# Two neighbouring PSUM banks filled as one unit, and one maximum, one exponential and one copy over both

## The chip, the cores and the metric

The kernel runs on one core of one Trainium2 chip. The metric is device time in microseconds; the lower the better. The engines are named as in the profile: PE is TensorE, DVE is VectorE, ACT is ScalarE, POOL is GpSimd, and SP is the queue that issues most of the transfers.

## What is computed

Input is x of 16 sequences of 512 tokens with 256 features. Three layers follow one another, each adding to x:

```python
x = x + 0.5 * ffn(layernorm(x), ...)
x = x + attn(layernorm(x), ...)
x = x + 0.5 * ffn(layernorm(x), ...)
```

The attention has 16 heads of 16 features. The first eight are causal, the last eight look only ahead, and each has a linear bias by distance:

```python
scores = einsum('bhqd,bhkd->bhqk', q, k) * (1.0 / sqrt(hd)) + bias[None]
out = einsum('bhqk,bhkd->bhqd', softmax(scores), v)
```

The feed-forward layer has two shared experts, and 16 routed experts of which each token takes its best two, weighted by their probabilities:

```python
out = einsum('tnm,nmd->td', silu(gs) * us, wd_s)
h = silu(g) * u * comb[:, :, None]
out = out + einsum('tem,emd->td', h, wd_r)
```

All of it is float32.

## The kernel before

Work is cut into named pieces, and for every piece the function `schedule` states, with `part(at, engine, cost, piece, needs, takes)`, an engine, a wished time `at`, a cost in planned microseconds, what must be done first, and which buffers it takes. `Plan.run` then lays the pieces out: it steps through planned time, and gives each free engine the ready piece with the smallest `at` whose buffers can be had. What comes out is a fixed order of pieces for each of the five engines, and a home for each buffer. `build` writes each engine's instructions in that order, with semaphore waits where one engine needs another. So a change of a cost or of the rule for buffers changes the order everywhere behind it.

PSUM has eight banks of 128 partitions by 512 float32. A piece that needs a bank names a use, and `BANKS` limits how many banks a use may hold at once: four for `row`, four for `score`, one for `out`, three for `fill` (everything else), and six for `wide` (everything else in the stages where no attention runs). Before the change every bank is taken singly: `place` gives the bank that has been free the longest, and a pair is simply two calls that return any two banks. On TensorE, `take` waits until the old tenant of the bank was read (`max_done`, `exp_done`, `ty_out` and so on).

The attention goes over 16 batches and, in each, over four groups of four heads (`b`, `g`). One group has ten units (`u`) of 128 x 512 scores, which are worked in five pairs (`v`), since two heads sit in the lower and in the upper 64 rows of TensorE:

- `rows` (TensorE, L1164, with a mask product L1180): the scores of two units, only for their maxima, into two `row` banks. VectorE then takes the maxima from each bank, in `maximum` (L1584): one reduction over 512 columns for units 0 to 3 (L1599), two over 384 and 128 columns for units 4 to 7 (L1599), and one over 2 x 256 columns for units 8 and 9 (L1593).
- `shift` (VectorE) and `shift out` (TensorE L1186, ACT L1378 and its transfer, L1383) put the negated maxima into rows of `q_stack` through a DMA.
- `scores` (TensorE, L1201): the same scores transposed, with the maxima taken off, into two `score` banks. ScalarE takes the exponential of each bank into `p_buf` (L1357).
- `mask` (POOL, L1804) zeroes one side of the diagonal blocks once a set of two or four units is there, and `values` (TensorE, L1221) multiplies by v into the `out` bank.

The routed experts work in 203 tiles of 256 sorted tokens, in five groups of batches: `tile transpose` (L1096), `tile hidden` (L1109) and `tile out` (L1121). The last writes two halves of 128 tokens x 256 features into two banks, and ScalarE copies each half (L1327). The first such stage and the last run without attention; the others are spread between attention pieces.

The lines on which the change rests are these:

```python
takes = [bank("row", piece, (piece, "DVE")) for piece in two]                      # 470
takes=[bank("score", score, (score, "ACT")) for score in two], lag=0.3)            # 485
bank(fill, ("ty", l, g, j, t), (made, "ACT")) for t in range(2)], lag=0.3)         # 380
two = [take(("row", b, g, u), max_done, b, g, u) for u in both_u]                  # 1157
act.activation(p_of(u), psum("score", *of)[:, :], ACT.Exp).then_inc(...)           # 1357
```

Of the kernel before, what the change touches and what calls it, by code (L numbers as in the profile page):

```python
# [5 lines left out]
F32 = mybir.dt.float32  # L6
# [4 lines left out]
ALU = mybir.AluOpType  # L11
# [93 lines left out]
BANKS = {"row": 4, "score": 4, "out": 1, "fill": 3, "wide": 6}  # L105
# [47 lines left out]
class Plan:  # L153
# [18 lines left out]
    def homes(self, kind):  # L172
        if kind.startswith("bank/"):
            return list(range(8))
        return list(range(self.size.get(kind, 1)))

    def run(self):
# [14 lines left out]
        def place(kind, got):  # L192

            if kind.startswith("bank/"):
# [3 lines left out]
                if len(mine) + sum(what == kind for _, what, _, _ in got) >= self.limit(use):  # L198
                    return None
                best = None  # L200
                for i in range(8):
                    old = tenant.get(("bank", i))
                    if any(home == ("bank", i) for home, _, _, _ in got):
                        continue
# [9 lines left out]
        while True:  # L214
            for n in NAMES:
# [25 lines left out]
                for home, what, who, freed in got:  # L241
                    old = tenant.get(home)
# [33 lines left out]
def schedule():  # L276
# [7 lines left out]
    def bank(use, key, *freed):  # L284
        return "bank/" + use, key, freed

# [70 lines left out]
    def tile(at, l, g, j, pace=1.0):  # L357
# [22 lines left out]
            bank(fill, ("ty", l, g, j, t), (made, "ACT")) for t in range(2)], lag=0.3)  # L380
        if many_tiles(l, g):

            part(at + 1.0 * pace, "ACT", 1.5, made, (made, "PE"),
                 takes=[("t_y", ("t_y", l, g, j), [(made, "ACT landed")])], lag=3.5)
        else:
            part(at + 1.0 * pace, "ACT", 0.8, made, (made, "PE"),
# [76 lines left out]
    for b in range(B):  # L463
        t = start + 16 * b
        for g in range(NG):
            at = t + 4 * g
            stacks = [(("qk put", b, g // 2, w), "SP") for w in range(2)]
            for v in range(PAIRS):
                rows, two = ("rows", b, g, v), [("row", b, g, u) for u in (2 * v, 2 * v + 1)]
                takes = [bank("row", piece, (piece, "DVE")) for piece in two]  # L470
# [6 lines left out]
            part(at + 3.7, "DVE", 0.45, shift, (("row", b, g, UNITS - 1), "DVE"))  # L477
# [3 lines left out]
            for v in range(PAIRS):  # L481
                scores, two = ("scores", b, g, v), [("score", b, g, u) for u in (2 * v, 2 * v + 1)]
                s = at + 4.9 + 0.76 * v
                part(s, "PE", 0.4, scores, (out, "ACT"),
                     takes=[bank("score", score, (score, "ACT")) for score in two], lag=0.3)
                for score in two:
                    u, c = score[3], set_of(score[3])
                    takes = [(f"p{c}", ("p", b, g, c), [(("values", b, g, c), "PE")])] if u == SETS[c][0] else []
                    part(s, "ACT", 0.6, score, (scores, "PE"), takes=takes)
            for c, (u0, u1) in enumerate(SETS):  # L490
                mask, values = ("mask", b, g, c), ("values", b, g, c)
                s = at + 4.9 + 0.38 * (u1 - 1)
                part(s + 0.2, "POOL", (0.65, 1.25, 0.65)[c], mask, *[(("score", b, g, u), "ACT") for u in range(u0, u1)])
# [67 lines left out]
def build(nc, book, plan, a, out):  # L561
    ctx = ExitStack()
    with ctx:
# [8 lines left out]
        bank = [ctx.enter_context(nc.psum_tensor(f"bank{i}", [P, 512], F32)) for i in range(8)]  # L572

        def psum(*key):
            return bank[plan.bank[key]]

# [246 lines left out]
        def _(sp):  # L823
# [16 lines left out]
            def do(name, *of):  # L840
# [70 lines left out]
                elif name == "tile put":  # L911
                    l, g, j = of
                    sp.wait_ge(*ty_out.at(*of, 1))
# [71 lines left out]
        def _(pe):  # L985
            tenant = {}

            def take(key, freed, *freed_key):
# [6 lines left out]
                return bank[i]  # L995

# [19 lines left out]
            def do(piece, name, *of):  # L1016
# [96 lines left out]
                elif name == "tile out":  # L1113
# [4 lines left out]
                    halves = [take(("ty", *of, t), ty_out, *of, t) for t in range(2)]  # L1118
# [32 lines left out]
                elif name == "rows":  # L1151
# [5 lines left out]
                    two = [take(("row", b, g, u), max_done, b, g, u) for u in both_u]  # L1157
# [31 lines left out]
                elif name == "scores":  # L1189
# [4 lines left out]
                    two = [take(("score", b, g, u), exp_done, b, g, u) for u in both_u]  # L1194
# [49 lines left out]
        def _(act):  # L1244
            def do(name, *of):
# [74 lines left out]
                elif name == "tile out":  # L1320
# [5 lines left out]
                    for t in range(2):  # L1326
                        act.activation(t_y[i][:, t, :], psum("ty", *of, t)[:, 0:D], ACT.Copy  # L1327
                                       ).then_inc(*ty_out.step(*of, t))
                    if many_tiles(l, g):
                        act.wait_ge(*ty_out.at(*of, 1))  # L1330
# [20 lines left out]
                elif name == "score":  # L1351
                    b, g, u = of
                    c = set_of(u)
                    act.wait_ge(*score_full.at(b, g, u // 2))
                    if u == SETS[c][0] and before["p", b, g, c]:
                        act.wait_ge(*o_full.at(*before["p", b, g, c][1:]))
                    act.activation(p_of(u), psum("score", *of)[:, :], ACT.Exp).then_inc(*exp_done.step(*of))  # L1357
# [58 lines left out]
        def _(dve):  # L1416
# [167 lines left out]
            def maximum(b, g, u):  # L1584
                dve.wait_ge(*row_full.at(b, g, u // 2))
                if u == 0 and before["pair", b, g]:
                    dve.wait_ge(*shift_step.at(*before["pair", b, g][1:], 1))
                src = psum("row", b, g, u)
                tiles = unit_tiles(g, u)
                largest = row_max[g % 2][:, :].rearrange("p (a j t) -> p a t j", a=2, t=NT)  # L1590
                if set_of(u) == 2:
                    hh, r = tiles[0]
                    ins = dve.tensor_reduce(largest[:, hh % 2, row_tile(g, hh, r), :],  # L1593
                                            src[:, :].rearrange("p (h s) -> p h s", h=2), X, ALU.max)
# [288 lines left out]
```

## Time and profile before

| | us |
|---|---|
| median of 3 runs | 2088.07 |
| lowest and highest | 2083.07, 2090.01 |
| the profiled execution | 2089.49 |
| its span in the trace | 2087.7 |
| TensorE busy | 1645.8 |
| VectorE busy | 1366.6 |
| ScalarE busy | 982.8 |
| GpSimd busy | 875.6 |
| mean granted TensorE clock | 0.88 of full speed |

Busy time of an engine is the sum over its instructions; the rest of the span it is idle. The chain that ended last is followed back from the last instruction, at each step to whatever released it. Only what stands on it sets the end of this one execution, though work close behind it takes over when something on it gets shorter. The attention runs from about 397 us to 1867 us of the span; before lie the shared experts of the first batches and the first stage of tiles, behind it the last stage of tiles.

### The profile page before, as it was taken

How to read it: one execution, taken by the hardware profiler on the slowest of the kernel's cores; microseconds unless marked ns; L12 is line 12 of the kernel's file. 1: busy time of each engine (PE TensorE's matmuls, PEld its weight loads, DVE VectorE, ACT ScalarE, POOL GpSimd, SP SyncE). 2: the span in 40 equal slices, each digit the busy share in tenths (PEclk: the TensorE clock that was granted, in tenths of full speed). 3: DMA queues.
4: the chain of work that ended last, by engine and by line, in shares of the span. 5: the costliest groups of instructions: out<-in, count | busy, mean ns of one | idle time of the engine just before them, and what ended most of it. 6: DMA issues, size and time to landing. Idle time of an engine off the chain costs nothing.

```text
span 2087.7 us, 40412 instructions
## 1 busy us (share of the span) xinstructions
PE 1645.8 (79%) x13132; PEld 1138.1 (55%) x13132; DVE 1366.6 (65%) x3721; ACT 982.8 (47%) x2205; POOL 875.6 (42%) x935
## 2 busy tenths in 40 slices
PE   2768995687889898987877989899787678798571
PEld 2656764554557565654544657566455435565450
DVE  4784555687856575677878777676678866654342
ACT  2334552253455555544544555555544245464240
POOL 1652346473433331354534353343426646031544
PEclk8888997798999999977988989999888789899795
DMA  7368963645887878546459786676736876866995
GB/s 214 127 207 245 294 206 113 122 118 118 210 233 211 241 198 222 160 118 134 93 112 237 164 233 178 173 200 146 182 68 154 241 222 176 219 209 195 311 380 165
DMA packets 303685, 393.91 MB, mean 189 GB/s; under 512 B 38476, under 2 KB 220108, under 8 KB 303452
## 3 DMA queue, kind: packets, MB, share of 16 engines
q1 hardware_dynamic: 236376, 268.08, 49.2%
q0 software_dynamic: 24576, 67.14, 10.7%
q10 hardware_dynamic: 42528, 56.11, 8.6%
q8 instruction: 110, 1.80, 0.4%
q14 instruction: 95, 0.78, 0.1%
HBM read 188.84 MB, written 155.39 MB: 165 GB/s over the span
## 4 chain that ended last, share of the span: by engine, by line
PE 37%; DMA 20%; DVE 17%; issue 8%; POOL 7%; SPq 6%; ACT 4%; ACTq 1%; POOLq 0%; DVEq 0%
PE bank L1109 5%; PE bank L999 4%; PE bank L1221 4%; DMA q_stack<-shift_t 4%; PE bank L1000 3%; PE bank L1001 3%; PE bank L1121 3%; PE bank L1201 3%; DMA den<-o_store 3%; PE bank L1234 2%; POOL sorted_x L1752 2%; DVE row_max L1599 2%; PE bank L1164 2%; PE bank L1096 2%; DVE den L1698 2%
## 5 line engine op out<-in xcount | busy, mean ns | idle before, releaser
L1357 ACT ACTIVATE p_buf<-bank 128x512 f32<-128x512 f32 x640 | 346.3, 603 | 186.8 <-PE bank L1201 147.7
L1599 DVE TENSOR_REDUCE row_max<-bank 128x1 f32<-128x512 f32 (+2 forms) x768 | 343.2, 502 | 80.2 <-PE bank L1180 79.3
L1804 POOL TENSOR_SCALAR_AFFINE_SELECT p_buf<-p_buf 128x512 f32<-128x512 f32 x256 | 161.0, 644 | 494.0 <-ACT p_buf L1357 493.4
L1752 POOL DMA_INDIRECT sorted_x<-xn,position x224 | 221.4, 989 | 91.5 <-issue 52.4
L1201 PE MATMUL bank<-q_stack,k_stack 52*128 52x512 f32 (+3 forms) x1024 | 170.7, 402 | 92.6 <-DMA q_stack<-shift_t 53.8
L1775 POOL DMA_INDIRECT y_tok<-sorted_y,position x192 | 185.5, 966 | 133.1 <-DVE x_att L1668 52.9
L1221 PE MATMUL bank<-p_buf,v_rows 128*32 128x512 f32 (+3 forms) x2048 | 198.5, 490 | 29.2 <-POOL p_buf L1804 28.7
L1327 ACT ACTIVATE t_y<-bank 128x256 f32<-128x256 f32 x406 | 133.6, 383 | 156.1 <-PE bank L1121 127.4
L1164 PE MATMUL bank<-k_stack,q_stack 50*128 50x512 f32 (+3 forms) x1024 | 169.0, 394 | 41.0 <-issue 14.0
L1652 DVE SCALAR_TENSOR_TENSOR t_g<-t_th,bank 128x128 f32<-128x128 f32 x203 | 57.1, 281 | 202.4 <-ACT t_th L1318 199.4
L1201 PEld LDWEIGHTS bank<-q_stack,k_stack 52*128 52x128 f32 x1024 | 94.0, 210 | 163.6 <-DMA q_stack<-shift_t 64.3
L1109 PE MATMUL bank<-t_xt,t_w 128*64 128x128 f32 x2192 | 159.8, 292 | 18.7 <-DMA t_w<-expert_w 16.2
L1312 ACT ACTIVATE t_xt<-bank 128x512 f32<-128x512 f32 x203 | 119.4, 600 | 91.7 <-PE bank L1096 83.8
L1782 POOL TENSOR_TENSOR hs_buf<-h_buf,hs_buf 128x512 fp32r<-128x512 f32 x64 | 82.1, 1283 | 186.3 <-ACT hs_buf L1282 185.4
L1109 PEld LDWEIGHTS bank<-t_xt,t_w 128*64 128x64 f32 x2192 | 126.2, 144 | 56.3 <-issue 31.4
L1164 PEld LDWEIGHTS bank<-k_stack,q_stack 50*128 50x128 f32 x1024 | 94.3, 202 | 95.3 <-issue 60.5
L1698 DVE RECIPROCAL den<-den 128x128 f32<-128x128 f32 x128 | 110.3, 913 | 23.3 <-DMA den<-o_store 23.3
L1318 ACT ACTIVATE t_th<-bank 128x128 f32<-128x128 f32 x203 | 57.0, 281 | 143.1 <-PE bank L1109 104.9
L1121 PE MATMUL bank<-t_w,t_h 64*128 64x256 f32 x548 | 100.6, 446 | 18.8 <-DVE t_h L1655 15.7
L999 PE MATMUL bank<-w_down,hs_buf 128*128 128x256 f32 x256 | 83.0, 324 | 39.4 <-POOL hs_buf L1782 38.1
L1096 PE MATMUL bank<-c,t_x 128*128 128x128 f32 x548 | 91.5, 296 | 17.7 <-DMA t_x<-sorted_x 13.4
L1221 PEld LDWEIGHTS bank<-p_buf,v_rows 128*32 128x32 f32 x2048 | 51.3, 115 | 97.3 <-issue 52.9
(190 smaller groups left out, 3697.1 us busy)
## 6 DMA issues: line engine op xcount, KB each, us to landing
t_w<-expert_w SPq DMA_DIRECT2D x137, 256.0 KB
t_x<-sorted_x SPq DMA_DIRECT2D x137, 256.0 KB
sorted_y<-t_y SPq DMA_DIRECT2D x137, 256.0 KB
q_stack<-qk_part SPq DMA_DIRECT2D x192, 128.0 KB
k_stack<-qk_part SPq DMA_DIRECT2D x192, 128.0 KB
sorted_x<-zeros SPq DMA_DIRECT2D x69, 256.0 KB, 3.3
p_buf<-expert_w SPq DMA_DIRECT2D x66, 256.0 KB, 4.8
p_buf<-sorted_x SPq DMA_DIRECT2D x66, 256.0 KB, 4.9
```

The costliest lines, as they stand in the source:

```text
L999: pe.matmul(dst, left(0), right(0), start=first, stop=False, skip_group_check=True)
L1109: ins = pe.matmul(ps[ME * t:ME * t + ME, P * i:P * i + P], of_half, xt[:, d, P * t:P * t + P], start=(d == 0 and i == 0), stop=(d == ND - ...
L1121: ins = pe.matmul(halves[t][:, 0:D], hidden[at, :], weights[at, ND * P:ND * P + D], start=True, stop=True)
L1164: pe.matmul(ps[:, col:col + k1 - k0], q_stack[at, slot, P * qt:P * qt + P], k_stack[at, slot, k0:k1], start=(n == 0), stop=False, skip_gro ...
L1201: ins = pe.matmul(ps[:, col:col + q1 - q0], k_stack[at, slot, P * kt:P * kt + P], q_stack[at, slot, q0:q1], start=(n == 0), stop=True, ski ...
L1221: ins = pe.matmul(ps[VR * hh:VR * hh + VR, q0:q1], v_rows[b % 2][:, v0:v0 + VR], p_of(u)[:, col:col + q1 - q0], start=(r == 0), stop=(r == 2),
L1357: act.activation(p_of(u), psum("score", *of)[:, :], ACT.Exp).then_inc(*exp_done.step(*of))
L1599: ins = dve.tensor_reduce(largest[:, hh % 2, row_tile(g, hh, r), hh // 2:hh // 2 + 1], src[:, col:col + q1 - q0], X, ALU.max)
L1698: dve.reciprocal(part, part).then_inc(*den_done.step(b, m, i))
L1752: pool.indirect_dma_start(sorted_x[l, group_of(l, b)], bass.IndirectOffsetOnAxis(ap=position[:, b, k, t:t + 1], axis=0), xn[buffer][:, t, ...
L1775: pool.indirect_dma_start(y[:, k, t, :], None, sorted_y[l, g], bass.IndirectOffsetOnAxis(ap=position[:, b, k, t:t + 1], axis=0)).then_inc( ...
L1804: pool.affine_select(blocks, blocks, [[0, GH], [1 if ahead else -1, P]], ALU.is_ge, zero, base=0, channel_multiplier=-1 if ahead else 1).t ...
```

## The change

Pairs become one unit everywhere. The eight banks are declared as four tensors of two banks each; a `row` pair, a `score` pair and the two halves of a `tile out` each take one such tensor, that is, banks i and i + 1 with even i, both at once and both back at once. One reduction instruction reads both banks of a `row` pair (two instructions for v = 2 and 3, where 384 and 128 columns have different places), one exponential reads both banks of a `score` pair (1024 columns), and one copy reads both halves of a tile's result (2 x 256 columns). The pieces `row` and `score` are thus half as many, and so are their semaphore steps.

Around it: a single bank is now chosen first among those whose neighbour is in use, and only then by the longest time free. The limit of `fill` goes from 3 to 4. The planned costs follow: a pair of reductions 1.23 or 1.38 instead of two of 0.69 or 0.83, a pair of exponentials 1.06 instead of two of 0.6, a tile's copy 0.62 instead of 0.8 (and 1.3 instead of 1.5 where ScalarE issues the transfer as well).

```diff
-BANKS = {"row": 4, "score": 4, "out": 1, "fill": 3, "wide": 6}
+BANKS = {"row": 4, "score": 4, "out": 1, "fill": 4, "wide": 6}
...
+            if kind.startswith("banks/"):
+                use = kind[6:]
...
+                if len(mine) + 2 > self.limit(use):
+                    return None
+                best = None
+                for i in range(0, 8, 2):
+                    old = [tenant[home] for home in (("bank", i), ("bank", i + 1)) if home in tenant]
+                    if all(finished(freed) for _, freed in old):
+                        when = max([-1.0] + [done[key][0] for _, freed in old for key in freed])
+                        if best is None or when < best[0]:
+                            best = when, i
+                return None if best is None else ("banks", best[1])
...
                 for i in range(8):
-                    old = tenant.get(("bank", i))
...
+                    old, beside = tenant.get(("bank", i)), tenant.get(("bank", i ^ 1))
                     if old is None or finished(old[1]):
-                        when = -1.0 if old is None else max(done[key][0] for key in old[1])
+                        when = (beside is None or finished(beside[1]),
+                                -1.0 if old is None else max(done[key][0] for key in old[1]))
...
         part(at + 1.0 * pace, "PE", 0.65, made, (hidden, "DVE"), takes=[
-            bank(fill, ("ty", l, g, j, t), (made, "ACT")) for t in range(2)], lag=0.3)
+            banks(fill, ("ty", l, g, j), (made, "ACT"))], lag=0.3)
...
-                for piece in two:
-                    part(at + 0.76 * v, "DVE", 0.83 if v in (2, 3) else 0.69, piece, (rows, "PE"))
+                part(at + 0.76 * v, "DVE", 1.38 if v in (2, 3) else 1.23, row, (rows, "PE"))
...
-                for score in two:
-                    u, c = score[3], set_of(score[3])
-                    takes = [(f"p{c}", ("p", b, g, c), [(("values", b, g, c), "PE")])] if u == SETS[c][0] else []
-                    part(s, "ACT", 0.6, score, (scores, "PE"), takes=takes)
+                c = set_of(2 * v)
+                takes = [(f"p{c}", ("p", b, g, c), [(("values", b, g, c), "PE")])] if 2 * v == SETS[c][0] else []
+                part(s, "ACT", 1.06, score, (scores, "PE"), takes=takes)
...
-        bank = [ctx.enter_context(nc.psum_tensor(f"bank{i}", [P, 512], F32)) for i in range(8)]
+        two_banks = [ctx.enter_context(nc.psum_tensor(f"banks{i}", [P, 2, 512], F32)) for i in range(4)]
+        bank = [two_banks[i // 2][:, i % 2, :] for i in range(8)]
...
+            def take_two(key, freed, *freed_key):
+
+                i = plan.bank[key]
+                for old, old_key in dict.fromkeys(tenant[n] for n in (i, i + 1) if n in tenant):
+                    pe.wait_ge(*old.at(*old_key))
+                tenant[i] = tenant[i + 1] = freed, freed_key
+                return bank[i], bank[i + 1]
...
-                    act.activation(p_of(u), psum("score", *of)[:, :], ACT.Exp).then_inc(*exp_done.step(*of))
+                    act.activation(p_buf[c][:, 2 * v - u0:2 * v - u0 + 2, :], psum_two("score", *of)[:, :, :], ACT.Exp
+                                   ).then_inc(*exp_done.step(*of))
...
-                        ins = dve.tensor_reduce(largest[:, hh % 2, row_tile(g, hh, r), hh // 2:hh // 2 + 1],
-                                                src[:, col:col + q1 - q0], X, ALU.max)
-                ins.then_inc(*max_done.step(b, g, u))
+                        ins = dve.tensor_reduce(largest[:, :, row_tile(g, hh, r), hh // 2],
+                                                src[:, :, col:col + q1 - q0], X, ALU.max)
+                ins.then_inc(*max_done.step(b, g, v))
```

The order of all engines changes with it. Two places show how. The first is VectorE's stream at the reciprocals of batch 1's second pair of groups (L1698; `o_got1` is the arrival of their denominators), among the maxima of a group of batch 2. Before:

```order
L1599 TENSOR_REDUCE row_max<-bank 128x1 [waits row_full]
L1599 TENSOR_REDUCE row_max<-bank 128x1
L1698 RECIPROCAL den<-den 128x128 [waits o_got1]
L1629 SCALAR_TENSOR_TENSOR h_buf<-th_buf,bank 128x512 [waits h_lo,h_hi,tanh_done]
L1599 TENSOR_REDUCE row_max<-bank 128x1 [waits row_full]
L1599 TENSOR_REDUCE row_max<-bank 128x1
L1634 TENSOR_TENSOR h_buf<-bank,h_buf 128x512 [waits up_full,h_step]
L1599 TENSOR_REDUCE row_max<-bank 128x1 [waits row_full]
L1599 TENSOR_REDUCE row_max<-bank 128x1
L1698 RECIPROCAL den<-den 128x128 [waits o_got1] x3
```

And with the change:

```order
L1728 RECIPROCAL den<-den 128x128 [waits o_got1]
L1659 SCALAR_TENSOR_TENSOR h_buf<-th_buf,banks 128x512 [waits h_lo,h_hi,tanh_done]
L1629 TENSOR_REDUCE row_max<-banks 128x2 [waits row_full]
L1629 TENSOR_REDUCE row_max<-banks 128x2
L1664 TENSOR_TENSOR h_buf<-banks,h_buf 128x512 [waits up_full,h_step]
L1728 RECIPROCAL den<-den 128x128 [waits o_got1] x3
L1623 TENSOR_REDUCE row_max<-banks 128x4 [waits row_full]
```

Two reductions of one unit became two of both units (each now yields two maxima per partition), and the second unit's two reductions, which stood behind the multiplication into `h_buf`, are gone.

The second place is TensorE's stream around the transpose of the first group's maxima in batch 2 (L1186 before, L1214 after), while tiles of the second stage run. L1096/L1124 is `tile transpose`, L1109/L1137 `tile hidden`, L1121/L1149 `tile out`, L1164/L1192 `rows`, L1201/L1229 `scores`. A wait on `max_done`, `exp_done`, `ty_out`, `th_step`, `tx_out`, `act_lo` or `o_copied` at a first product is for its bank, except `th_step` at `tile out` and `tx_out` at `tile hidden`, which are data too. Before:

```order
L1121 MATMUL bank<-t_w,t_h 128x256 [waits th_step,exp_done]
L1121 MATMUL bank<-t_w,t_h 128x256
L1109 MATMUL bank<-t_xt,t_w 64x128 [waits tx_out,tw_in0]
L1109 MATMUL bank<-t_xt,t_w 64x128 x7
L1096 MATMUL bank<-c,t_x 128x128 [waits max_done,tx_in2]
L1096 MATMUL bank<-c,t_x 128x128 x3
L1109 MATMUL bank<-t_xt,t_w 64x128 [waits max_done,tx_out,tw_in1]
L1109 MATMUL bank<-t_xt,t_w 64x128 x7
L1186 MATMUL bank<-cbf,shift 32x128 [waits ty_out,shift_step]
L1221 MATMUL bank<-p_buf,v_rows 32x256 [waits masked]
L1221 MATMUL bank<-p_buf,v_rows 32x256 x3
L1164 MATMUL bank<-k_stack,q_stack 128x384 [waits max_done,ty_out]
```

And with the change:

```order
L1214 MATMUL banks<-cbf,shift 32x128 [waits max_done,shift_step]
L1229 MATMUL banks<-q_stack,k_stack 128x256 [waits ty_out]
L1229 MATMUL banks<-q_stack,k_stack 128x256 x3
L1192 MATMUL banks<-k_stack,q_stack 128x512 [waits exp_done]
L1192 MATMUL banks<-k_stack,q_stack 128x512
L1208 MATMUL banks<-cbf 128x128 x2
L1124 MATMUL banks<-c,t_x 128x128 [waits tx_out,tx_in0]
L1124 MATMUL banks<-c,t_x 128x128 x3
L1137 MATMUL banks<-t_xt,t_w 64x128 [waits th_step,tx_out,tw_in2]
L1137 MATMUL banks<-t_xt,t_w 64x128 x7
L1149 MATMUL banks<-t_w,t_h 128x256 [waits max_done,th_step]
L1149 MATMUL banks<-t_w,t_h 128x256
```

A pair's first product, which waited for up to two old tenants (`max_done,ty_out`), now waits for one where the pair of banks was a pair before. Behind the transpose, where `values` stood, the last `scores` of the group before now stands.

## Rows read from the trace of the kernel before

**Rows 1.** the page, busy time of each engine, share of the span, instructions

```profile
span 2087.7 us, 40412 instructions
...
PE 1645.8 (79%) x13132; PEld 1138.1 (55%) x13132; DVE 1366.6 (65%) x3721; ACT 982.8 (47%) x2205; POOL 875.6 (42%) x935
```

**Rows 2.** busy time of each engine in three stretches, with granted clock

```profile
core 0: us, PE busy (x) PEld busy (x) DVE busy (x) ACT busy (x) POOL busy (x), PEclk, DMA share, GB/s
0.00:397.00 397.00, 278.80 (x1959) 221.33 (x1960) 230.20 (x775) 155.25 (x364) 181.59 (x179) 0.86 0.64 195
397.00:1867.00 1470.00, 1239.21 (x10013) 827.87 (x10016) 1059.89 (x2714) 751.83 (x1644) 606.90 (x668) 0.89 0.69 176
1867.00:2088.00 221.00, 127.77 (x1169) 88.92 (x1161) 76.51 (x234) 75.69 (x198) 87.06 (x89) 0.81 0.80 261
```

**Rows 3.** the page, the chain that ended last, by engine

```profile
PE 37%; DMA 20%; DVE 17%; issue 8%; POOL 7%; SPq 6%; ACT 4%; ACTq 1%; POOLq 0%; DVEq 0%
```

**Rows 4.** the chain by line within 397 to 1867 us

```profile
by line: issue 6.8%; PE bank L1221 5.4%; PE bank L1109 5.0%; DMA q_stack<-shift_t 4.8%; PE bank L999 4.5%; PE bank L1201 4.2%; DMA den<-o_store 3.6%; PE bank L1000 3.5%; PE bank L1001 3.5%; DVE row_max L1599 3.3%; PE bank L1234 3.2%; PE ban
```

**Rows 5.** costliest groups, shapes apart: busy us, mean ns, idle before

```profile
L1357 ACT ACTIVATE p_buf<-bank 128x512 f32<-128x512 f32 x640 | 346.3, 603 | 186.8 <-PE bank L1201 147.7 <-issue 16.9 <-PE bank L1221 16.7
...
L1599 DVE TENSOR_REDUCE row_max<-bank 128x1 f32<-128x512 f32 x256 | 165.4, 680 | 53.3 <-PE bank L1180 52.9
...
L1599 DVE TENSOR_REDUCE row_max<-bank 128x1 f32<-128x384 f32 x256 | 139.8, 546 | 26.9 <-PE bank L1180 26.4 <-issue 0.4
L1327 ACT ACTIVATE t_y<-bank 128x256 f32<-128x256 f32 x406 | 133.6, 383 | 156.1 <-PE bank L1121 127.4 <-issue 22.0 <-DMA sorted_y<-t_y 4.1
...
L1599 DVE TENSOR_REDUCE row_max<-bank 128x1 f32<-128x128 f32 x256 | 71.2, 278 | 0.0
...
L1593 DVE TENSOR_REDUCE row_max<-bank 128x2 f32<-128x512 f32 x128 | 82.9, 681 | 25.7 <-PE bank L1180 25.1
```

**Rows 6.** VectorE in order of time: start, us, what, xcount

```profile
895.56 1.87 DVE L1599 TENSOR_REDUCE row_max<-bank 128x1 f32<-128x512 f32 x3
899.37 2.08 DVE L1599 TENSOR_REDUCE row_max<-bank 128x1 f32<-128x384 f32 x6 [1.94 <-PE bank L1180]
```

**Rows 7.** ScalarE in order of time, exponentials

```profile
1039.36 1.08 ACT L1357 ACTIVATE p_buf<-bank 128x512 f32<-128x512 f32 x2 [2.42 <-PE bank L1201]
...
1042.76 2.06 ACT L1357 ACTIVATE p_buf<-bank 128x512 f32<-128x512 f32 x4 [0.87 <-PE bank L1201]
```

**Rows 8.** ScalarE in order of time, copies of a tile's results

```profile
650.51 0.66 ACT L1327 ACTIVATE t_y<-bank 128x256 f32<-128x256 f32 x2 [0.76 <-PE bank L1121]
```

**Rows 9.** who TensorE waited for, 397 to 1867 us: total us, times, longest

```profile
PE bank L1201 <- DMA q_stack<-shift_t: 52.2, 21, 8.2
PE bank L1221 <- POOL p_buf L1804: 28.7, 25, 4.4
PE bank L1186 <- DVE shift L1691: 13.6, 9, 5.9
...
PE bank L1201 <- ACT p_buf L1357: 12.9, 23, 1.4
PE bank L1201 <- DVE row_max L1599: 12.3, 15, 2.4
...
PE bank L1164 <- DVE row_max L1599: 9.2, 16, 1.4
...
PE bank L1201 <- DVE row_max L1593: 5.4, 6, 2.4
...
PE bank L1164 <- ACT p_buf L1357: 2.9, 6, 1.0
...
PE bank L1164 <- DVE row_max L1593: 2.7, 3, 1.3
```

**Rows 10.** who the other engines waited for, same stretch

```profile
POOL p_buf L1804 <- ACT p_buf L1357: 482.0, 104, 38.1
ACT p_buf L1357 <- PE bank L1201: 147.5, 94, 7.6
...
ACT shift_t L1378 <- PE bank L1186: 56.8, 24, 6.9
...
DVE row_max L1599 <- PE bank L1180: 79.3, 66, 7.1
```

More of the change, by code:

```diff
@@ L197, in place @@
                 mine[:] = [freed for freed in mine if not finished(freed)]
-                if len(mine) + sum(what == kind for _, what, _, _ in got) >= self.limit(use):
+                if len(mine) >= self.limit(use):
                     return None
@@ L241, in run @@
                 for home, what, who, freed in got:
+                    if home[0] == "banks":
+                        self.bank[who] = home[1]
+                        for i in range(2):
+                            tenant["bank", home[1] + i] = who, freed
+                            in_use[what[6:]].append(freed)
+                        continue
                     old = tenant.get(home)
@@ L468, in schedule @@
             for v in range(PAIRS):
-                rows, two = ("rows", b, g, v), [("row", b, g, u) for u in (2 * v, 2 * v + 1)]
-                takes = [bank("row", piece, (piece, "DVE")) for piece in two]
+                rows, row = ("rows", b, g, v), ("row", b, g, v)
+                takes = [banks("row", row, (row, "DVE"))]
                 if v == 0:
@@ L481, in schedule @@
             for v in range(PAIRS):
-                scores, two = ("scores", b, g, v), [("score", b, g, u) for u in (2 * v, 2 * v + 1)]
+                scores, score = ("scores", b, g, v), ("score", b, g, v)
                 s = at + 4.9 + 0.76 * v
                 part(s, "PE", 0.4, scores, (out, "ACT"),
-                     takes=[bank("score", score, (score, "ACT")) for score in two], lag=0.3)
-                for score in two:
-                    u, c = score[3], set_of(score[3])
-                    takes = [(f"p{c}", ("p", b, g, c), [(("values", b, g, c), "PE")])] if u == SETS[c][0] else []
-                    part(s, "ACT", 0.6, score, (scores, "PE"), takes=takes)
+                     takes=[banks("score", score, (score, "ACT"))], lag=0.3)
+                c = set_of(2 * v)
+                takes = [(f"p{c}", ("p", b, g, c), [(("values", b, g, c), "PE")])] if 2 * v == SETS[c][0] else []
+                part(s, "ACT", 1.06, score, (scores, "PE"), takes=takes)
             for c, (u0, u1) in enumerate(SETS):
@@ L492, in schedule @@
                 s = at + 4.9 + 0.38 * (u1 - 1)
-                part(s + 0.2, "POOL", (0.65, 1.25, 0.65)[c], mask, *[(("score", b, g, u), "ACT") for u in range(u0, u1)])
+                part(s + 0.2, "POOL", (0.65, 1.25, 0.65)[c], mask,
+                     *[(("score", b, g, v), "ACT") for v in range(u0 // 2, u1 // 2)])
                 takes = [bank("out", ("o", b, g), (("o put", b, g), "ACT"))] if c == 0 else []
@@ L1116, in do @@
                     weights, hidden = t_w[w_home(l, g, j)], t_h[index["t_h", l, g, j]]
-                    halves = [take(("ty", *of, t), ty_out, *of, t) for t in range(2)]
+                    halves = take_two(("ty", *of), ty_out, *of)
                     for t in range(2):
@@ L1156, in do @@
                     both_u = 2 * v, 2 * v + 1
-                    two = [take(("row", b, g, u), max_done, b, g, u) for u in both_u]
+                    two = take_two(("row", *of), max_done, *of)
                     for n in range(len(unit_tiles(g, 2 * v))):
@@ L1193, in do @@
                     both_u = 2 * v, 2 * v + 1
-                    two = [take(("score", b, g, u), exp_done, b, g, u) for u in both_u]
+                    two = take_two(("score", *of), exp_done, *of)
                     for n in range(len(unit_tiles(g, 2 * v))):
```

58 lines of the change are left out of this document (29 added, 29 removed).

## The prediction

> **What bounds the kernel now.** First the busy times: no engine is full. TensorE is busy 79% of the span, VectorE 65%, ScalarE 47% [rows 1]. By stretch, TensorE is busy 84% of the attention stretch (1239 of 1470 us), VectorE 72%, ScalarE 51% [rows 2]. Second, the chain that ended last: 37% of it is TensorE's, 20% DMA, 17% VectorE's, and only 4% ScalarE's [rows 3]. Within the attention stretch the maxima (L1599) are 3.3% of the chain, 48.5 us, and the exponentials (L1357) are not among its ten longest lines, so they are under 3.2% [rows 4]. Third, what TensorE waited for there: most for the transfer of the maxima into `q_stack` (52.2 us), then for the masks (28.7), the `shift` (13.6), and for banks to be read out: by the exponentials 12.9 + 2.9, by the maxima 12.3 + 9.2 + 5.4 + 2.7. These six are 45.4 us in 69 waits, 0.66 us each [rows 9]. Fourth, the other side: ScalarE waited 147.5 us for scores to exponentiate, and VectorE 79.3 us for rows to reduce [rows 10]. So the engines that the change relieves are more often the ones that wait. The kernel is a web of waits around a TensorE that is nearly full; the relief is worth only what of it lies on the chain, and the new order of the pieces is worth something that has to be bounded.
>
> **The reductions.** Before there are 256 + 256 + 256 + 128 = 896 of them, 459.3 us busy [rows 5]; after, 448. What merges away is one fixed part each. The slope is (680 - 546) / 128 = 1.047 ns a column [rows 5], so 512 columns are 536 ns. Back to back, three reductions of 512 take 1.87 us, hence (1.87 - 0.68) / 2 = 0.595 from start to start, and the fixed part is 0.059. Six in the pattern 384, 128 take 2.08 us, and from first start to last start 1.80 = 3 x 0.402 + 2 x 0.134 + 5 fixed parts, so 0.065 each [rows 6]. I take 0.06: 448 x 0.06 = 27 us of VectorE time. The whole duration has a larger fixed part, 680 - 536 = 144 ns, but neighbours overlap in it, so it is the upper end, reached only where VectorE comes from idle.
>
> **The exponentials and copies.** 640 exponentials become 320. Slope (603 - 383) / 256 = 0.859 ns a column [rows 5]; four back to back take 2.06 us, so (2.06 - 0.60) / 3 = 0.486 from start to start, of which 0.440 is columns and 0.046 fixed [rows 7]. 320 x 0.046 = 15 us. Seen from one pair: 1.08 us now, 0.603 + 0.440 = 1.04 then. The 406 copies become 203: a pair takes 0.66 us [rows 8], one 512-column instruction 0.60, so 203 x 0.06 = 12 us. Together 27 us of ScalarE.
>
> **What of this lies on the path.** For the reductions, the 48.5 us on the chain are 13% of L1599's 376 us [rows 4, 5]: 0.13 x 27 = 3.5 us. The upper end uses VectorE's share as a whole, 17% of 2087.7 against 1366.6 busy, 26%: 7 us. For ScalarE, 4% of 2087.7 is 84 us of 982.8, 8.5%: 2.3 us. That is 6 us directly, 9 at the upper end.
>
> The Trainium skill ("Perfetto Trace Analysis", Optimizing Scalar/DVE Operations) puts the fixed cost of an instruction that reads PSUM at about 125 ns on VectorE and 51 ns on ScalarE. By that the path would gain an estimated 448 x 0.125 x 0.26 + 523 x 0.051 x 0.085 = 17 us instead of 9. For ScalarE the trace agrees (0.046 us); for VectorE it shows half (0.06 us), and the sum above goes by the trace.
>
> **An instruction over two banks.** The trace has none, so its cost is bounded. Lower: the second bank is just 512 more columns, as above; it cannot be less, since the slope is the same from 128 to 512 columns [rows 5]. Upper: crossing into the second bank costs a whole start again, 0.144 us on VectorE and 0.163 on ScalarE, so that a pair takes 2 x 0.68 = 1.36 us where the back-to-back pair takes 1.28. Then VectorE would lose 448 x 0.085 = 38 us and the path about 0.13 to 0.26 of it, 5 to 10 us. I take the lower end: the reduction over 2 x 256 columns, already a pattern with a break, costs 681 ns against 680 for one run of 512 [rows 5].
>
> **The new waits.** `take_two` waits for both old tenants before the first product, but so did the two calls before; nothing is added there. What is added is that both banks of a pair come back together. A single bank (`fill`) could be had after the first 0.6 us of a pair, now after 1.04 to 1.2. That can only hurt a piece that wants a bank in just that moment. Also, on ScalarE a ready `shift out` (L1378), the step ahead of TensorE's longest wait [rows 9], may stand behind an exponential of 1.04 us where it stood behind one of 0.6. ScalarE spends 346 of 1470 us in exponentials, so 24% of 64 such pieces meet one, and half a further 0.44 us each is 3 us; half of those have slack: I take 1 us. The masks need whole sets, and `values` whole masks; for them the pair is ready 0.04 us sooner, not later.
>
> **The order.** This is the largest unknown. The planner priced a group's maxima at 6 x 0.69 + 4 x 0.83 = 7.46 us where the trace gives 6 x 0.595 + 4 x 0.667 = 6.24 [rows 6]; after the change it prices them at 3 x 1.23 + 2 x 1.38 = 6.45 where I expect 3 x 1.13 + 2 x 1.19 = 5.8. The excess falls from 1.2 to 0.7 us a group, so the planned order fits the real one better, and `fill` may hold a fourth bank, which lets a tile's pieces stand ready where TensorE now idles. What there is to win is TensorE's idle time in the attention stretch, 1470 - 1239 = 231 us [rows 2]. Everything of the bank waits gone would be -45 us; every one of them doubled, +45 us. Nearest to what changes is the gap between the two excesses, 0.5 us x 64 groups = 32 us of VectorE time, which by the same 26% is 8 us. I take -8, with the ends -35 and +30. In the first tile stage and in the last nothing much is expected, as TensorE and the transfers set the pace there, and ScalarE is busy only 39% and 34% [rows 2].
>
> **The sum.** -3.5 - 2.3 + 1 - 8 = -13 us. The profiled execution took 2089.5 us (span 2087.7), so 2076.5; the median of the runs is 1.4 us lower, so 2075.
>
> **Rivals.**
>
> *Hidden.* The relieved engines wait for TensorE anyway, the pieces behind them start when a transfer lands, and the orders are worth the same. For it: ScalarE's 4% of the chain, and its 147.5 us of waiting for scores [rows 3, 10]. Against: 48.5 us of maxima on the chain [rows 4]. Time: 2088 less 0 to 5, 2086.
>
> *The order helps much more.* With a truer plan and the fourth `fill` bank, half of the bank waits (23 us) and a quarter of the 81 us of waits on masks and on the `q_stack` transfer (20 us) [rows 9] go, besides the 6 us: about 2045 at best, 2055 as a middle. For it: so much of TensorE's idle time is short waits. Against: the 52.2 us on `q_stack` are the way of a transfer, 2.5 us each in 21 waits, which no engine time shortens.
>
> *Slower: pairs starve.* There are four pairs of banks. `out` holds one bank nearly always, which leaves its neighbour to singles; two `row` pairs and two `score` pairs at their limits would want four pairs, and every `tile out` a further one. A pair must find both neighbours read out, and one late single blocks it. The place is the first product of `rows` and `scores`, L1164 and L1201, where 69 waits of 0.66 us stand now. It decides from 20 more such waits on, since 20 x 0.66 = 13 us is the whole gain; at half as many again (35) the time is 2088 + 23 - 13 = 2098, at twice as many 2088 + 45 - 13 = 2120. I price it at 2105. For it: 45.4 us of such waits already with a free choice of banks [rows 9]. Against: the same pieces took two banks each before, and the limits of `row` and `score` held them to two pairs each before as well.
>
> The skill's same page says that where ScalarE or VectorE are not saturated but cause bubbles on other engines, breaking instructions up may let work complete sooner, which is the reverse of this change. The trace fits its condition: 65% and 47% busy [rows 1], 45.4 us of bubbles [rows 9]. What it gives here is this last rival's time.
>
> *It does not do what it says.* If a two-bank instruction runs as two, nothing is saved and the order remains: 2080 to 2094, by the upper end above. It lies inside the others.
>
> **How the numbers follow.** Forecast (2064 to 2082): 0.41. Much more (below 2064): 0.18. Hidden (2082 to 2094): 0.22. Starved (above 2094): 0.19. About 0.3%, 6 us, is what a measurement of this kernel can tell from no change. Faster than 2081.8 is thus 0.59, within 2081.8 to 2094.3 it is 0.22, slower 0.19. The range runs from the middle of the second case's reach, 2050, to 2098, half as many waits again; some 0.06 are left out below and 0.12 above.
>
> **What would show it.** The reductions: 448 instructions, about 1.22 us for 1024 columns and 0.95 for 2 x 384, some 410 us of busy time in the records; 1.36 us would show the upper end. The exponentials: 320 of 1.04 us; the copies: 203 of 0.60. TensorE's busy time and its clock (0.89 in the attention stretch) stay, since its work is the same; if the clock there moves by 0.01, 1239 x 0.01 / 0.89 = 14 us of TensorE time move with it, more than the direct gain. The waits for banks at L1164 and L1201 (their new lines L1192 and L1229): about 45 us if I am right, below 25 in the second rival, above 65 in the third. I would be wrong if the new order shifts the waits on `q_stack` and the masks, 81 us now, by more than 20 us either way, as nothing in the trace of before tells how the planner's order meets the real transfers.

## The result, and the profile after

| | before | after |
|---|---|---|
| median of 20 runs, us | 2085.89 | 2069.65 |
| lowest and highest | 2073.59, 2101.11 | 2058.82, 2081.55 |
| ratio, 95% interval | 1 | 0.9932 (0.9912 to 0.9951) |
| the profiled execution | 2089.49 | 2078.23 |

The change makes the kernel 0.7% faster, 14 us by the ratio (the two medians alone lie 16 us apart); 2075 was forecast. A second comparison of the same two kernels, with other runs (below), gave 0.9964 (0.9937 to 0.9990). So the gain is about 0.4 to 0.7%, and the two intervals together reach from 0.1 to 0.9%. In the rest, "the base" is the changed kernel at these two ratios; their mean, weighted by the number of its runs, is 0.9944.

The page of the changed kernel, busy times and the chain by engine:

```profile
span 2076.5 us, 38761 instructions
...
PE 1656.5 (80%) x13132; PEld 1142.2 (55%) x13132; DVE 1341.1 (65%) x3273; ACT 950.4 (46%) x1682; POOL 872.5 (42%) x935
...
PE 41%; DVE 17%; DMA 16%; issue 9%; SPq 7%; ACT 4%; POOL 4%; ACTq 1%; POOLq 0%; DVEq 0%
```

Against [rows 1, 3], VectorE has 448 instructions less and ScalarE 523 less; the chain has less DMA and POOL on it and more TensorE. The groups that answer to [rows 5], shapes apart:

```profile
L1385 ACT ACTIVATE p_buf<-banks 128x1024 f32<-128x1024 f32 x320 | 321.5, 1024 | 244.1 <-PE banks L1229 185.8 <-issue 31.3 <-PE banks L1249 23.0
...
L1629 DVE TENSOR_REDUCE row_max<-banks 128x2 f32<-128x1024 f32 x128 | 154.9, 1216 | 69.4 <-PE banks L1208 68.4 <-issue 0.6
...
L1629 DVE TENSOR_REDUCE row_max<-banks 128x2 f32<-128x768 f32 x128 | 121.7, 950 | 39.1 <-PE banks L1208 38.8
L1354 ACT ACTIVATE t_y<-banks 128x512 f32<-128x512 f32 x203 | 121.0, 597 | 121.7 <-PE banks L1149 104.6 <-DMA sorted_y<-t_y 8.9 <-ACT o_raw L1393 2.8
...
L1623 DVE TENSOR_REDUCE row_max<-banks 128x4 f32<-128x1024 f32 x64 | 77.7, 1214 | 25.0 <-PE banks L1208 24.9
...
L1629 DVE TENSOR_REDUCE row_max<-banks 128x2 f32<-128x256 f32 x128 | 53.0, 414 | 0.0
```

The second bank is just more columns: 1216 ns for 1024 where the slope gives 680 + 536 = 1216, and 1024 ns for the exponential where it gives 1043. The end of crossing a bank at the price of a start (1.36 us) is ruled out. The idle time ahead of the exponentials grew from 187 to 244 us and ahead of the maxima from 106 to 133 us. Over the whole span VectorE is busy 25.5 us less and idle 14 us more, and ScalarE is busy 32.4 us less and idle 21 us more: more than half of what the two engines saved turned into idle time.

Back to back, the answer to [rows 6] from VectorE's timeline and to [rows 7] from ScalarE's:

```profile
479.20 2.41 DVE L1629 TENSOR_REDUCE row_max<-banks 128x2 f32<-128x1024 f32 x3
```

```profile
1033.88 3.77 ACT L1385 ACTIVATE p_buf<-banks 128x1024 f32<-128x1024 f32 x4 [1.69 <-PE banks L1229]
```

The three are 1024, 768 and 256 columns: 2.41 - 0.41 = 2.00 from first to last start, of which 1.87 are columns, so 0.06 us of fixed part each, as before. A pair of exponentials takes (3.77 - 1.02) / 3 = 0.92 us where two took 0.97.

What TensorE waited for in the attention stretch (397 to 1860 us; total us, times, longest), to be held against [rows 9]:

```profile
PE banks L1229 <- DMA q_stack<-shift_t: 29.9, 15, 4.5
PE banks L1124 <- DMA t_x<-sorted_x: 23.7, 6, 9.5
PE banks L1137 <- DMA t_w<-expert_w: 21.1, 6, 6.0
PE banks L1249 <- POOL p_buf L1834: 14.3, 18, 1.8
PE banks L1229 <- ACT p_buf L1385: 13.6, 19, 1.7
...
PE banks L1192 <- DVE row_max L1629: 8.4, 16, 1.0
PE banks L1192 <- ACT p_buf L1385: 7.3, 13, 1.2
...
PE banks L1229 <- DVE row_max L1629: 4.0, 6, 1.3
...
PE banks L1192 <- DVE row_max L1623: 1.1, 3, 0.4
PE banks L1229 <- DVE row_max L1623: 1.1, 3, 0.4
```

The six kinds of waits for a bank at `rows` and `scores` are 35.5 us in 60 waits; they were 45.4 in 69. The waits on `q_stack` and on masks fell from 52.2 and 28.7 to 29.9 and 14.3 us. The waits for transfers of tiles rose to 44.8 us in 12 waits, from 24.5 in 9 before:

```profile
PE bank L1096 <- DMA t_x<-sorted_x: 13.4, 4, 6.3
...
PE bank L1109 <- DMA t_w<-expert_w: 11.1, 5, 3.8
```

How far one execution speaks for a kernel shows in a second trace of the changed kernel, from the second comparison: the bank waits are 35.5 us there too (56 waits), but `q_stack` and masks are 39.1 and 15.2 us, and transfers of tiles 33.9 us. All waits of TensorE in this stretch (397 to 1860 us) add up to 226.4 us before, and to 215.1 and 218.7 us in the two traces of the change.

### The profile page after: what moved, and what is told of

Same layout as the page of the kernel before. It is cut to its first block, busy times and chain, and to the rows that moved or that the text cites. A ratio compares the mean times of both kernels' runs of the same rounds, so it can differ in the third digit from the quotient of the medians.

```text
span 2076.5 us, 38761 instructions
## 1 busy us (share of the span) xinstructions
PE 1656.5 (80%) x13132; PEld 1142.2 (55%) x13132; DVE 1341.1 (65%) x3273; ACT 950.4 (46%) x1682; POOL 872.5 (42%) x935
## 4 chain that ended last, share of the span: by engine, by line
PE 41%; DVE 17%; DMA 16%; issue 9%; SPq 7%; ACT 4%; POOL 4%; ACTq 1%; POOLq 0%; DVEq 0%
PE banks L1137 6%; PE banks L1027 5%; PE banks L1249 5%; PE banks L1028 4%; PE banks L1149 4%; PE banks L1029 4%; PE banks L1229 3%; PE banks L1124 3%; SPq L963 3%; PE banks L1262 3%; PE banks L1192 3%; DMA q_stack<-shift_t 3%; DMA t_w<-expert_w 2%; DVE row_max L1629 2%; DMA t_x<-sorted_x 2%
## 5 line engine op out<-in xcount | busy, mean ns | idle before, releaser
L1385 ACT ACTIVATE p_buf<-banks 128x1024 f32<-128x1024 f32 x320 | 321.5, 1024 | 244.1 <-PE banks L1229 185.8
L1629 DVE TENSOR_REDUCE row_max<-banks 128x2 f32<-128x1024 f32 (+2 forms) x384 | 316.1, 860 | 108.5 <-PE banks L1208 107.2
L1249 PE MATMUL banks<-p_buf,v_rows 128*32 128x512 f32 (+3 forms) x2048 | 200.1, 494 | 21.9 <-POOL p_buf L1834 14.3
L1229 PE MATMUL banks<-q_stack,k_stack 52*128 52x512 f32 (+3 forms) x1024 | 167.6, 399 | 58.0 <-DMA q_stack<-shift_t 29.9
L1192 PE MATMUL banks<-k_stack,q_stack 50*128 50x512 f32 (+3 forms) x1024 | 170.9, 401 | 38.5 <-issue 12.8
L1137 PE MATMUL banks<-t_xt,t_w 128*64 128x128 f32 x2192 | 162.4, 294 | 28.6 <-DMA t_w<-expert_w 24.4
L1354 ACT ACTIVATE t_y<-banks 128x512 f32<-128x512 f32 x203 | 121.0, 597 | 121.7 <-PE banks L1149 104.6
L1340 ACT ACTIVATE t_xt<-banks 128x512 f32<-128x512 f32 x203 | 120.5, 599 | 106.9 <-PE banks L1124 86.8
L1137 PEld LDWEIGHTS banks<-t_xt,t_w 128*64 128x64 f32 x2192 | 127.6, 146 | 67.0 <-issue 35.2
L1229 PEld LDWEIGHTS banks<-q_stack,k_stack 52*128 52x128 f32 x1024 | 92.3, 210 | 119.6 <-DMA q_stack<-shift_t 35.8
L1192 PEld LDWEIGHTS banks<-k_stack,q_stack 50*128 50x128 f32 x1024 | 96.1, 210 | 98.3 <-issue 59.2
L1124 PE MATMUL banks<-c,t_x 128*128 128x128 f32 x548 | 93.5, 299 | 32.1 <-DMA t_x<-sorted_x 26.5
L1149 PE MATMUL banks<-t_w,t_h 64*128 64x256 f32 x548 | 99.8, 443 | 12.6 <-DVE t_h L1685 10.0
```

Source lines behind the costliest of these rows:

```text
L1124: ins = pe.transpose(ps[:, RT * d + P * t:RT * d + P * t + P], t_x[i][:, t, P * d:P * d + P], ident32)
L1137: ins = pe.matmul(ps[ME * t:ME * t + ME, P * i:P * i + P], of_half, xt[:, d, P * t:P * t + P], start=(d == 0 and i == 0), stop=(d == ND - ...
L1149: ins = pe.matmul(halves[t][:, 0:D], hidden[at, :], weights[at, ND * P:ND * P + D], start=True, stop=True)
L1192: pe.matmul(ps[:, col:col + k1 - k0], q_stack[at, slot, P * qt:P * qt + P], k_stack[at, slot, k0:k1], start=(n == 0), stop=False, skip_gro ...
L1229: ins = pe.matmul(ps[:, col:col + q1 - q0], k_stack[at, slot, P * kt:P * kt + P], q_stack[at, slot, q0:q1], start=(n == 0), stop=True, ski ...
L1249: ins = pe.matmul(ps[VR * hh:VR * hh + VR, q0:q1], v_rows[b % 2][:, v0:v0 + VR], p_of(u)[:, col:col + q1 - q0], start=(r == 0), stop=(r == 2),
```

## The experiments

Every ratio is to the kernel before, run on the same chip in the same session, with its 95% interval. The experiments ran in three sessions, on two chips: the first held the split of all pairs, the old planned costs, the first run with a limit of 3 and the nudge of the kernel before; the second the three runs under "Which of the two engines" and the quartered exponentials; the third the rest. The changed kernel itself ran beside only those of the second. Between kernels of different sessions the ratios are compared, and the changed kernel's own two ratios lie 0.3% apart.

**The instructions alone, order kept.** Theory A: the gain is the fixed parts saved. Theory B: it is the new order and homes. The first experiment keeps everything of the change but issues each pair as two. The signal stays on the last of them, so both banks are still handed back together. The lines for the exponentials and for most of the reductions (those for units 8 and 9 and for a tile's copy are split in the same way):

```diff
-                    act.activation(p_buf[c][:, 2 * v - u0:2 * v - u0 + 2, :], psum_two("score", *of)[:, :, :], ACT.Exp
-                                   ).then_inc(*exp_done.step(*of))
+                    for a in range(2):
+                        for x in range(0, S, 512):
+                            ins = act.activation(p_buf[c][:, 2 * v - u0 + a, x:x + 512],
+                                                 psum_two("score", *of)[:, a, x:x + 512], ACT.Exp)
+                    ins.then_inc(*exp_done.step(*of))
...
-                        ins = dve.tensor_reduce(largest[:, :, row_tile(g, hh, r), hh // 2],
-                                                src[:, :, col:col + q1 - q0], X, ALU.max)
+                            ins = dve.tensor_reduce(largest[:, a, row_tile(g, hh, r), hh // 2:hh // 2 + 1],
+                                                    src[:, a, col:col + q1 - q0], X, ALU.max)
```

> Order, homes of buffers, waits and planned costs of the changed kernel, but every exponential, copy and reduction over two banks is issued as two over one bank each, the signal on the second. If the direct saving carries the gain (theory A, 6 to 9 us by my sum), this is 6 to 9 us slower than the changed kernel: ratio to the kernel before 0.996 to 0.998. If the new order carries it (theory B), the ratio stays at 0.993. If the instructions alone were worth all of it, 1.000.

Measured: 1.0023 (0.9995 to 1.0051), so slower than the changed kernel by 0.8% against the mean of the base. With the order, the homes and the waits of the change, but without its instructions, nothing is left of the gain. Theory B falls, for this order. The size is less certain: 0.6 to 0.9%, 12 to 19 us, against the two ratios of the base, is more than the doses below account for.

**Which of the two engines.** The same, one engine at a time, with the base run again beside them.

> The changed kernel once more, as the base of the three beside it: 0.993 of the kernel before, between 0.991 and 0.995.

Measured: 0.9964 (0.9937 to 0.9990).

> The changed kernel with its reductions alone issued per bank (896 instead of 448), order and homes unchanged. The first run of this kind, with all three split, cost 0.9% of the time, 19 us, where my sum had 6. If VectorE's part of it is the larger, as VectorE is 17% of the chain and ScalarE 4%, this is 0.6% slower than the changed kernel, ratio 0.999; by my first sum it is 3.5 to 7 us, 0.995 to 0.997.

Measured: 0.9998 (0.9972 to 1.0023), 7 us slower than the base beside it. The intervals of the two ratios overlap, but both contain the scatter of the kernel before; 12 runs against 12 runs, the difference of the means is 7.4 us, 2 to 13 at 95%.

> The changed kernel with exponentials and copies alone issued per bank (1046 instead of 523), all else unchanged. If ScalarE's part is small, as its 4% of the chain says, the ratio is 0.994 to 0.995 (2 to 3 us). If the two parts are alike, 0.997.

Measured: 0.9942 (0.9913 to 0.9971), not slower than the base beside it (3 us faster, plus or minus 6). The two halves together thus cost 4 us, plus or minus 8, where the split of all three cost 12 to 19. The runs can't tell whether that is scatter or whether the halves add up to more when both are split.

**Larger doses.** Effects of 2 to 9 us are at the edge of what runs can tell, so each engine was given more of the same load.

> The changed kernel with each exponential in four instructions of 256 columns (1280 instead of 320), nothing else changed: 960 further fixed parts of 0.055 us, 53 us of ScalarE time. By ScalarE's share of the chain (8.5% of its busy time) it costs 4.5 us, ratio 0.995. If a third of every ScalarE microsecond reaches the end, as the first run of this kind suggests for both engines together, it costs 17 us, ratio 1.001.

The edit is the one above with a step of 256 columns, for exponentials only. Measured: 0.9964 (0.9937 to 0.9991), the same as the base beside it. Its costliest group of ScalarE:

```profile
L1387 ACT ACTIVATE p_buf<-banks 128x256 f32<-128x256 f32 x1280 | 382.0, 413 | 245.0 <-PE banks L1229 186.0 <-issue 33.5 <-PE banks L1249 21.6
```

The instructions are there, 960 more, and still ScalarE waits 245 us ahead of them, as in the changed kernel (244.1). ScalarE is busy 1004.1 us, 54 more than in the changed kernel. By the means of 12 runs each, this cost 2 us, plus or minus 5: anything from nothing to 0.14 us for each us of ScalarE, with the 4.5 us of the lower expectation inside.

> The changed kernel with four extra reductions over 2 x 8 columns ahead of each pair's own (1280 more, results unused), order and homes unchanged: about 0.06 + 0.017 = 0.077 us each, 98 us of VectorE time. With 13% of VectorE's time in the maxima reaching the end, 13 us slower than the changed kernel, ratio 1.000 to 1.001; with 26%, 25 us, 1.006; if the 8 to 14 us that the split of the reductions cost for 27 us is the true rate (0.3 to 0.5), 30 to 50 us, 1.009 to 1.018.

```diff
+                    for i in range(4):
+                        at = 8 * ((PAIRS * g + v) % 20) + 2 * i
+                        dve.tensor_reduce(spare_max[:, at:at + 2], src[:, :, 0:8], X, ALU.max)
                     for hh, r in tiles:
```

Measured: 1.0086 (1.0051 to 1.0121), clear of the base at either ratio. From VectorE's timeline of this run:

```profile
892.06 0.41 DVE L1632 TENSOR_REDUCE spare_max<-banks 128x2 f32<-128x16 f32 x4
892.39 1.28 DVE L1636 TENSOR_REDUCE row_max<-banks 128x2 f32<-128x768 f32 x2
```

Four take 0.33 us from start to start, so 320 x 0.33 = 106 us were added. They cost 1.22 to 1.54% of 2086, 25 to 32 us, by the two ratios of the base: 0.24 to 0.30 us for each us of VectorE, and 0.15 to 0.38 with the intervals of the ratios.

**The order and its planned costs.** The change carries new planned costs, a limit of 4 for `fill` and a new rule for single banks. The first two were varied; the rule for single banks was not varied by itself. First the scatter: one planned cost moved by 0.01 us, which describes nothing.

> The kernel before with one planned cost changed that describes nothing better or worse (the copy of a transposed tile 0.59 instead of 0.58), which reorders 58% of TensorE's pieces. It shows how far two orders of the same quality lie apart. If the order is a lottery of a size that explains the result, the ratio is off 1 by 0.005 or more; if such orders are equal, within 0.002 of 1.

Measured: 0.9993 (0.9964 to 1.0022). This one alone said that orders are alike. Then the limit:

> The changed kernel with the fill limit back at 3. If the fourth bank for other work is what helps, the ratio returns to 0.998 or more, and the TensorE waits for transfers of tiles and masks grow by 10 us or more. If it does nothing, 0.993.

Measured: 1.0069 (1.0041 to 1.0097). The waits that were to grow did not: transfers of tiles and masks are 55.3 us in this trace, 59.1 and 49.1 in the two of the change. And the same limit with the nudge:

```diff
-        part(at, "ACT", 0.58, flip, (flip, "PE"))
+        part(at, "ACT", 0.59, flip, (flip, "PE"))
```

> The changed kernel with the fill limit at 3 and the copy of a transposed tile planned at 0.59 instead of 0.58, which gives another order (71% of TensorE's pieces elsewhere). If the limit of 3 itself costs the 1.3% seen, the ratio is again about 1.005 or more; if that order was only an unlucky one, it comes back to 0.993 to 0.998.

Measured: 0.9917 (0.9886 to 0.9948). Both kernels have pairs, a limit of 3 and the same work, and they differ by 1.5%, 31 us, across two sessions, where the change itself differed by 0.3%. Without the nudge the kernel is behind the kernel before; with it, it is level with the change or ahead of it. Busy time in the attention stretch, first for the slower and then for the faster (columns as in [rows 2]):

```profile
397.00:1860.00 1463.00, 1237.43 (x9826) 815.60 (x9826) 1008.38 (x2234) 717.24 (x1196) 602.68 (x664) 0.88 0.67 173
```

```profile
397.00:1860.00 1463.00, 1252.15 (x10036) 823.85 (x10038) 1022.92 (x2266) 728.13 (x1217) 608.61 (x669) 0.90 0.69 177
```

In the same 1463 us the slower one got through 9826 products and the faster through 10036, at a granted clock of 0.88 and 0.90. These clocks are of one execution each; over their 12 runs both kernels have a mean granted clock of 0.879, so the clock does not carry the 1.5%. TensorE is busy more in the faster one, so the difference is in its idle time: its waits in this stretch add up to 221.9 and 207.0 us, and no single wait carries it.

> The kernel before with the fill limit at 4 and nothing else. If the fourth bank helps by itself, 0.995 or less; if it only pays off together with pairs (a tile's result needs two banks at once), or not at all, 1.000 within 0.003.

Measured: 0.9974 (0.9944 to 1.0003). Without pairs the fourth bank does nothing that can be told from an ordinary other order.

> The changed kernel with the planned costs of before (a pair of maxima 1.38 or 1.66, a pair of exponentials 1.2, a copy 0.8 or 1.5), pairs and the fill limit of 4 kept. If the better fit of the planned costs is what the order gains (8 us in my sum), ratio 0.996 to 0.998. If the fit is worth nothing, 0.993 give or take what any other order does.

Measured: 0.9892 (0.9851 to 0.9933). And with the nudge:

> The changed kernel with the old planned costs and the same nudge (45% of TensorE's pieces elsewhere). If the higher planned costs are the better ones with pairs, the ratio is again 0.989; if 0.9892 was a lucky order, 0.993 to 0.998.

```diff
-                part(at + 0.76 * v, "DVE", 1.38 if v in (2, 3) else 1.23, row, (rows, "PE"))
+                part(at + 0.76 * v, "DVE", 1.66 if v in (2, 3) else 1.38, row, (rows, "PE"))
...
-                part(s, "ACT", 1.06, score, (scores, "PE"), takes=takes)
+                part(s, "ACT", 1.2, score, (scores, "PE"), takes=takes)
```

Measured: 0.9860 (0.9818 to 0.9903), median 2055.48 us: the fastest kernel here, 1.4% ahead of the kernel before, and ahead of the change beyond both its intervals. Two orders planned with the costs of before came out at 0.989 and 0.986. That the truer costs give the better order is thus not borne out. Whether the higher costs are better in themselves, or these are two good draws, stays open, since two orders with a limit of 3 lay 1.5% apart.

## Why the prediction was right, and where it was not

**The sum held and two of its terms did not, which is partly luck.** 2075 was forecast, 13 us of gain; measured are 0.68% or 14 us by the ratio of the first comparison, and 0.36% or 8 us by that of the second. It is right in sign and size, by terms that missed in opposite ways: the direct gain was put too low, and 8 of the 13 us were ascribed to the order, which did not bring them.

**The fixed parts** were right: 0.06 us on VectorE and about 0.05 on ScalarE, before and after, and no price for the second bank. The Trainium skill's figure of 125 ns for VectorE on PSUM ("Perfetto Trace Analysis", Optimizing Scalar/DVE Operations) is twice what either trace shows back to back.

**What of it reaches the end** was taken too low for VectorE, and this term was mis-sized. I had two shares, 13% (the maxima's part of the chain by their own busy time) and 26% (VectorE's whole share), chose the first, and got 3.5 us. The dose of 106 us gives 0.24 to 0.30, by its intervals 0.15 to 0.38: 26% lies inside and 13% just below. At that rate the 27 us saved are worth 6 to 8 us; the direct split gave 7 us, against the base beside it. A reason that fits, though no run tests it by itself: any us taken off VectorE moves everything queued behind it on VectorE, not only the maxima. For ScalarE the 8.5% are not contradicted: 53 us would cost 4.5, and the 2 us measured, plus or minus 5, cannot tell that from nothing. The 1 us for a `shift out` behind a longer exponential is below what any run here can show.

**The order, -8 us,** is the step that failed. With the new order and homes but without the merged instructions the kernel is at 1.0023 or, with only the maxima split, 0.9998: this order is worth 0, or a few us to the wrong side, and the 8 us forecast (0.996) lie outside both intervals. The reason given, truer planned costs, is contradicted by the two kernels with the old costs, which are the fastest. What the step had right is its width: I gave -35 to +30, and the draws lie between 0.986 and 1.0069. The two with the old costs, at 2059 and 2055, reach the time of the rival in which the order helps much more, yet not by its mechanism: it wanted the bank waits below 25 us, and they are 42.2 and 39.0 us there. (That rival's best case is also mis-added: 2088 less 23, 20 and 6 is 2039, not 2045.)

**The waits on `q_stack` and the masks.** The prediction said that it would be wrong if these 81 us moved by more than 20, and they did: down by 37 us in one trace of the change and by 27 in the other. They went with the order, for with all pairs split they are 49.6 us. But that kernel is no faster than the one before: its waits for transfers of tiles are 37.6 us instead of 24.5, and all its waits together 222.0 instead of 226.4. Most of what the order took from one kind of wait came back in others.

**Starved pairs** did not come: 60 waits of 0.59 us where 69 of 0.66 stood. I had expected about 45 us to stay, and 35.5 did, in both traces of the change. With all pairs split in the same order they are 43.7 us, so this fall seems to come with the merged instructions, as far as single traces tell. The rule of the Trainium skill ("Perfetto Trace Analysis", Optimizing Scalar/DVE Operations) that breaking instructions up may help where ScalarE and VectorE are not full finds no support here: the kernel before, which hands each bank on by itself, is the slower one, though in another order. The split of all pairs does not test it, since it hands both banks on together. Nor was all of it **hidden**: for ScalarE nothing could be seen, for VectorE the saving reached the end in part.

**TensorE's clock** was expected to stay. In the attention stretch it was 0.89 before and 0.89 and 0.90 in the two traces of the change, so one trace cannot settle it. The runs can: over those of the second session the mean granted clock of the whole execution was 0.884 for the kernel before and 0.880 with the change, and in the first session 0.884 before and 0.879 with all pairs split. Among the runs of the kernel before, a run with 0.01 more clock took 12 to 16 us less, close to the 14 us of the prediction. By these numbers the change gives back an estimated 6 us to the clock, which is the size of its other terms, and the order's worth above has such a loss in it. What lowers the clock stays open.

## What to carry to other kernels

Merging two instructions into one over neighbouring banks saved their fixed part and nothing more (here about 0.06 us each). As a first estimate of what of it counts, take the engine's whole share of the chain over its share of busy time: that is 0.26 for VectorE, where 0.24 to 0.30 was measured, and 0.085 for ScalarE, where the runs leave anything up to 0.14. One case does not make it a rule. Where a planner lays the order out, every edit draws a new order as well: run two or three versions that differ only by a meaningless nudge before a result of one per cent is put down to the edit. To know what a few us on an engine are worth, add a hundred of them and measure, rather than take away the few.

## What was not expected

A planned cost changed by 0.01 us moved the changed kernel with a limit of 3 by 1.5% (1.0069 and 0.9917), more than twice the effect of the change itself. The same nudge moved the kernel before by 0.07% and the one with the old planned costs by 0.3%, neither clear of noise: how far an order falls from its neighbour cannot be read from one nudge. And 960 more instructions on ScalarE, 54 us more of its busy time, had no effect that 12 runs could show.
